# A feed-forward kernel with a fast matrix product: a pair's fourth product moves into the next pair's run, and the rows follow sooner

### What does this kernel compute?

```python
Wi_b, Wo_b = Wi[expert_idx], Wo[expert_idx]              # 8 x (512 x 2048), 8 x (2048 x 512)
h = gelu(einsum('bsh,bhi->bsi', x, Wi_b) + bi_b)         # x: 8 x 512 x 512, f32
o = einsum('bsi,bih->bsh', h, Wo_b) + bo_b
r = o + x
y = (r - mean(r)) * rsqrt(var(r) + 1e-12) * g_b + be_b
# rotation: (y0, y1) by theta, (y2, y3) by phi
out = stack([y0*ct + y1*st, -y0*st + y1*ct, y2*cp + y3*sp, -y2*sp + y3*cp])
```

### What does the change do?

The fourth product of a pair leaves its place between two row tiles and stands in the next pair's run, behind the fifth product (only a batch's last pair keeps it behind its own rows). The upper tile always has bank 0, the side sums bank 2, and the lower tiles take banks 1 and 3 in turn. Behind a run come the rows of the former pair's lower tile and of this pair's upper tile. ScalarE activates the former lower tile between the copies of fifth and partial; VectorE makes its h_low after the weight sums and ahead of upper_right, and low_w(t + 1) stands behind lower_right. The first batch's last half chunks, the close of a batch's rows, and the place of the angles' reduction and of the sines (now at the start) change too.

```diff
-        LOWER, SIDE = 1, 2
-        def upper(t):
-            return 0 if t % 4 == 0 else 3
+        UPPER, SIDE = 0, 2
+        def lower(t):
+            return 1 if t % 4 == 2 else 3
         def sum_bank(b, t):
-            if not in_pair(b, t):
-                return t % RING
-            return LOWER if t % 2 else upper(t)
+            if in_pair(b, t):
+                return lower(t - 1) if t % 2 else UPPER
+            if t < RING:
+                return t if is_first(b) else (SIDE, 3)[t]
+            return (3, SIDE, UPPER, 1)[t % RING]
...
-            def six_products(b, t):
+            def run(b, t):
...
-                product(upper(t), weights_in(b, t, 0), x_part(0, 0), onto=False).then_inc(first_summed, 1)
+                product(UPPER, weights_in(b, t, 0), x_part(0, 0), onto=False).then_inc(first_summed, 1)
...
                 product(SIDE, weights_summed(1), x_summed(1), onto=False).then_inc(fifth_summed, 1)
+                if t - 2 in pair_tiles(b):
+                    fourth_product(b, t - 2)
                 pe.wait_ge(seeded, n)
...
+            def rows_behind(b, t):
+                if t == direct_tiles(b):
+                    return (t - 1,) if is_first(b) else (0, 1, t)
+                if is_first(b) and t == RING + 2:
+                    return (t - 2, t - 1, t)
+                return (t - 1, t)
...
                 for t in pair_tiles(b):
-                    six_products(b, t)
-                    if is_first(b) and t == RING:
-                        add_tile(b, t - 1)
+                    run(b, t)
+                    if t + 2 in pair_tiles(b):
+                        for ready in rows_behind(b, t):
+                            add_tile(b, ready, first=(not is_first(b) and ready == 0))
+                    else:
+                        add_tile(b, t - 1, shares=range(SB // 2))
                         fourth_product(b, t)
-                        continue
-                    add_tile(b, t - LAG, first=(t == LAG))
-                    fourth_product(b, t)
-                    add_tile(b, t - 1)
+                        add_tile(b, t - 1, shares=range(SB // 2, SB))
...
                 if not last:
+                    close_rows(b, 0, (EARLY,))
                     for s in range(SB):
-                        close_rows(b, s, range(EARLY, TILES))
+                        if s + 1 < SB:
+                            close_rows(b, s + 1, (EARLY,))
+                        close_rows(b, s, (TILES - 1,))
...
             def seed_lower(b, t):
-                act.wait_ge(hidden_ready, TILES * b + t)
                 act.wait_ge(first_summed, nth(b, t))
-                act.copy(h_bank[:, LOWER, 0:HALF], h_bank[:, upper(t), 0:HALF]).then_inc(seeded, 1)
+                act.copy(h_bank[:, lower(t), 0:HALF], h_bank[:, UPPER, 0:HALF]).then_inc(seeded, 1)
...
                 act.copy(fifth[:], h_bank[:, SIDE, 0:HALF]).then_inc(fifth_copied, 1)
+                if t - 2 in pair_tiles(b):
+                    activate(b, e, t - 1)
                 act.wait_ge(sixth_summed, n)
...
+            act.dma_start(angle[:], angles.to_broadcast([P, BATCHES * 2])).then_inc(angle_landed, 16)
...
             high_x(0, range(1))
+            sines()
             high_w_in(0, 0, 1, first_landed)
...
                     if following and t + 2 < TILES:
                         sum_weights(*following)
+                    if t - 2 in pair_tiles(b):
+                        low_h(b, t - 1)
                     upper_right(b, t)
-                    low_w(b, t + 1)
-                    lower_right(b, t)
-                    low_h(b, t)
-                    early = is_first(b) and t == RING
+                    if not last_pair:
+                        lower_right(b, t)
                     if early:
                         low_w(b, t + LAG)
+                    else:
+                        low_w(b, t + 1)
+                    if last_pair:
+                        lower_right(b, t)
+                    low_h(b, t)
                     if following and t + 2 < TILES:
                         low_s(*following)
                     if not early:
                         low_w(b, t + LAG)
-                    low_h(b, t + 1)
+                    if last_pair:
+                        low_h(b, t + 1)
...
             dve.memset(zeros[:], 0.0).then_inc(zeros_ready, 1)
+            reduce_angles()
             low_x(0, range(1))
```

More of the change, by code:

```diff
@@ L87, in build @@
         table_loader = sb("table_loader", [P, 1], F32)
+        sine_loader = sb("sine_loader", [P, 1], F32)
         expert = sb("expert", [1, BATCHES], I32)
@@ L307, in _ @@
                 sp.dma_start(w_raw[:, t, WI:], weights[e_first, t][:, WI:]).then_inc(w_landed[t], 16)
-            sp.dma_start(angle[:], angles.to_broadcast([P, BATCHES * 2])).then_inc(angle_landed, 16)
             load_batch(0, None)
@@ L378, in six_products @@
                 pe.wait_ge(hidden_ready, TILES * b + t - 1)
-                product(upper(t), weights_in(b, t, 0), x_part(0, 0), onto=False).then_inc(first_summed, 1)
+                product(UPPER, weights_in(b, t, 0), x_part(0, 0), onto=False).then_inc(first_summed, 1)
                 if is_first(b) and t == RING:
                     add_tile(b, t - LAG)
-                pe.wait_ge(t_split, 2 * b + 1)
+                if t == direct_tiles(b):
+                    pe.wait_ge(t_split, 2 * b + 1)
                 pe.wait_ge(s_split, n)
                 product(SIDE, weights_summed(1), x_summed(1), onto=False).then_inc(fifth_summed, 1)
+                if t - 2 in pair_tiles(b):
+                    fourth_product(b, t - 2)
                 pe.wait_ge(seeded, n)
-                product(upper(t), weights_in(b, t, 1), x_part(1, 0)).then_inc(hidden_summed, 1)
-                product(LOWER, weights_summed(2), x_summed(2)).then_inc(sixth_summed, 1)
+                product(UPPER, weights_in(b, t, 1), x_part(1, 0)).then_inc(hidden_summed, 1)
+                product(lower(t), weights_summed(2), x_summed(2)).then_inc(sixth_summed, 1)
                 pe.wait_ge(fifth_copied, n)
@@ L391, in six_products @@
                 pe.wait_ge(partial_copied, n)
-                pe.wait_ge(t_split, 2 * b + 2)
-                product(LOWER, weights_summed(3), x_summed(3)).then_inc(seventh_summed, 1)
+                if t == direct_tiles(b):
+                    pe.wait_ge(t_split, 2 * b + 2)
+                product(lower(t), weights_summed(3), x_summed(3)).then_inc(seventh_summed, 1)
             def fourth_product(b, t):
@@ L397, in fourth_product @@
                 pe.wait_ge(lower_right_ready, nth(b, t))
-                product(LOWER, weights_in(b, t + 1, 1), x_summed(4)).then_inc(hidden_summed, 1)
+                product(lower(t), weights_in(b, t + 1, 1), x_summed(4)).then_inc(hidden_summed, 1)
+            def rows_behind(b, t):
+                if t == direct_tiles(b):
+                    return (t - 1,) if is_first(b) else (0, 1, t)
+                if is_first(b) and t == RING + 2:
+                    return (t - 2, t - 1, t)
+                return (t - 1, t)
             def first_group():
@@ L424, in first_group, with chunk @@
                         pe.matmul(h_bank[:, t, :], w_low[:, t, cols], x_high[:, k, :], start=False, stop=False)
[L425 to L433, removed]
+                def chunk(t, k):
+                    cols = slice(k * P, (k + 1) * P)
+                    return three_products(h_bank[:, t, :], (w_high[:, t, cols], w_low[:, t, cols]),
+                                          (x_high[:, k, :], x_low[:, k, :]), False, k == KC - 1)
+                k = KC // 2
+                pe.wait_ge(x_split, k + 1)
+                pe.wait_ge(wi_split, k + 2)
+                for t in range(LAG):
+                    chunk(t, k)
+                pe.wait_ge(x_split, KC)
+                pe.wait_ge(wi_split, KC + 1)
+                for t in range(LAG):
+                    chunk(t, KC - 1).then_inc(hidden_summed, 1)
+                for t in range(LAG, RING):
+                    chunk(t, k)
+                    chunk(t, KC - 1).then_inc(hidden_summed, 1)
             def add_share(b, t, s, first, last):
@@ L439, in add_share, with add_tile @@
                                       tuple(w[:, WI:] for w in weights_of), first, last)
-            def add_tile(b, t, first=False):
+            def add_tile(b, t, first=False, shares=range(SB)):
                 pe.wait_ge(h_split, TILES * b + t + 1)
@@ L446, in add_tile @@
                     pe.wait_ge(w_split, t + 1)
-                for s in range(SB):
+                for s in shares:
                     if first and not is_first(b):
@@ L451, in add_tile @@
                     mm = add_share(b, t, s, first, False)
-                mm.then_inc(tile_used, 1)
+                if s == SB - 1:
+                    mm.then_inc(tile_used, 1)
             def close_rows(b, s, tiles):
@@ L458, in close_rows @@
```

(84 more changed lines are left out.)

### Where does the old version spend its time?

One profiled execution on the slowest core, in us unless ns is written; L12 is line 12 of the kernel. 1 busy time (PEld: TensorE's weight loads), 2 busy tenths in 40 slices (PEclk: granted clock), 3 DMA queues, 4 the chain that ended last, 5 costly groups with the idle time before them and its releaser, 6 DMA issues.

```text
span 697.1 us, 12632 instructions
## 1 busy us (share of the span) xinstructions
PE 687.8 (99%) x4037; PEld 607.1 (87%) x4037; DVE 579.8 (83%) x973; ACT 464.6 (67%) x752; POOL 78.2 (11%) x132
## 2 busy tenths in 40 slices
PE   8999999999999999999999999999999999999996
PEld 5889888998898988989889988899889899899884
DVE  5877598897987979988798887988889888888767
ACT  5776767658676576666776577675677666776661
POOL 0100003200041000500004000130001300013002
PEclk9999999999999999999999999999999999999999
DMA  7863245734457244573446634464354653357401
GB/s 220 299 151 120 92 150 202 163 121 131 148 204 173 97 150 150 195 171 109 140 137 208 183 105 151 137 195 164 117 169 156 164 165 116 106 184 185 131 16 60
DMA packets 37001, 105.23 MB, mean 151 GB/s; under 512 B 4082, under 2 KB 6258, under 8 KB 35954
## 3 DMA queue, kind: packets, MB, share of 16 engines
q1 hardware_dynamic: 32082, 96.03, 40.3%
q0 software_dynamic: 4608, 8.39, 8.2%
q10 hardware_dynamic: 288, 0.52, 0.2%
HBM read 96.54 MB, written 8.39 MB: 151 GB/s over the span
## 4 chain that ended last, share of the span: by engine, by line
PE 94%; DVE 1%; ACT 1%; DMA 1%; SPq 1%; POOL 1%; issue 1%; POOLq 0%; ACTq 0%; DVEq 0%
PE row_bank L326 16%; PE row_bank L327 16%; PE row_bank L328 16%; PE h_bank L347 13%; PE h_bank L348 13%; PE h_bank L349 12%; PE h_bank L326 3%; PE h_bank L328 3%; PE h_bank L327 3%; DMA w_raw<-weights_dram 1%; ACT squares L565 0%; DVE result L813 0%; DVE rows L784 0%; POOL var_eps L1017 0%; SPq L290 0%
## 5 line engine op out<-in xcount | busy, mean ns | idle before, releaser
L326 PE MATMUL row_bank<-w_high,h_high 128*128 128x512 f32 x504 | 197.3, 391 | 0.0
L327 PE MATMUL row_bank<-w_low,h_high 128*128 128x512 f32 x504 | 197.2, 391 | 0.0
L328 PE MATMUL row_bank<-w_high,h_low 128*128 128x512 f32 x504 | 196.2, 389 | 0.0
L714 DVE TENSOR_TENSOR w_low<-w_raw,w_high 128x1024 fp32r<-128x1024 f32 x122 | 135.0, 1107 | 35.7 <-ACT w_high L516 35.6
L516 ACT CAST w_high<-w_raw 128x1024 fp32r<-128x1024 f32 x122 | 116.5, 955 | 14.1 <-PE row_bank L328 14.0
L523 ACT ACTIVATE hidden<-h_bank,bias 128x512 f32<-128x512 f32 x128 | 87.8, 686 | 41.8 <-DVE h_bank L770 25.6
L328 PEld LDWEIGHTS row_bank<-w_high,h_low 128*128 128x128 f32 x504 | 94.7, 188 | 20.5
L326 PEld LDWEIGHTS row_bank<-w_high,h_high 128*128 128x128 f32 x504 | 94.9, 188 | 16.6
L327 PEld LDWEIGHTS row_bank<-w_low,h_high 128*128 128x128 f32 x504 | 94.9, 188 | 15.7
L720 DVE TENSOR_TENSOR h_low<-hidden,h_high 128x512 fp32r<-128x512 f32 x126 | 87.0, 691 | 19.1 <-ACT h_high L529 18.6
L347 PE MATMUL h_bank<-t_high,s_high 128*128 128x256 f32 x318 | 90.8, 286 | 0.4 <-DVE s_low L740 0.2
(11 more groups left out here) (126 smaller groups left out, 1249.7 us busy)
## 6 DMA issues: line engine op xcount, KB each, us to landing
w_raw<-weights_dram SPq DMA_DIRECT2D x124, 512.0 KB, 3.3
x_residual<-x_rows_dram SPq DMA_DIRECT2D x8, 1024.0 KB, 5.4
x_residual<-params_dram POOLq DMA_DIRECT2D x32, 256.0 KB, 6.8
out_dram<-result SPq DMA_DIRECT2D x32, 256.0 KB, 3.9
x_raw<-xT_dram SPq DMA_DIRECT2D x30, 256.0 KB, 4.0
param<-params_dram SPq DMA_DIRECT2D x8, 512.0 KB, 6.1
w_raw<-weights_dram SPq DMA_DIRECT2D x7, 256.0 KB, 5.2
x_raw<-xT_dram ACTq DMA_DIRECT2D x2, 256.0 KB, 3.3
```

Source lines behind the costliest of these rows:

```text
L326: pe.matmul(bank, s_high, m_high, start=first, stop=False)
L327: pe.matmul(bank, s_high, m_low, start=False, stop=False)
L328: return pe.matmul(bank, s_low, m_high, start=False, stop=last)
L714: dve.tensor_tensor(low[:, part], w_raw[:, t % RING, part], as_f32(high[:, part]), ALU.subtract).then_inc(w_split, 1)
```

### How fast was the old version?

| | |
|---|---|
| median of three runs | 699.19 us |
| the profiled execution's own time | 698.8 us |
| its span | 697.1 us |
| TensorE matmul busy | 687.8 us (99%), 4037 matmuls |
| TensorE weight load busy | 607.1 us (87%) |
| VectorE busy | 579.8 us (83%) |
| ScalarE busy | 464.6 us (67%) |
| GpSimd busy | 78.2 us (11%) |
| DMA | 105.23 MB, 151 GB/s over the span |
| granted TensorE clock, mean | 0.998 |
| chain that ended last | TensorE 94%; VectorE, ScalarE, DMA, SyncE's queue, GpSimd, issue 1% each |

### Did it help?

Change in run time: +2.7%.

The changed kernel takes 717.81 us (median of six runs, 716.15 to 720.26) beside 699.2 us before: a ratio of 1.0267, 95% interval 1.0251 to 1.0283. It is 18.6 us slower.

The account below looks back on a forecast made before the run. The prediction took TensorE to bound the kernel. Gains of 2.7 us (seed's copy) and 0.5 us (w_low waits), less 0.5 us at the start, made 2.7 us less: 696.5 us, 80% range 693.5 to 702.5 us.

Parts of the forecast that it names:

- TensorE bounds the kernel; no more than about 5 us can come back: Middle batches: TensorE is busy throughout and its matmuls keep number and width, so the gain is at most about 5 us.
- The seed's copy will be covered: 2.7 us: Second product of each of 53 pairs: its first matmul no longer waits 0.05 us for ScalarE's copy, 2.7 us gained.
- The weight loads' waits on w_low move; I count on 0.5 us less: Ten places where weight loads wait for w_low, 3.0 us in all: VectorE's new order moves them, 0.5 us gained.
- The strongest way to slower: Weight sums wait for a load; sums and h_low hold TensorE 1.5 us in seven batches: 706 us; slower 0.27.
- The angles and sines at the start may cost 0.5 us: Kernel start: angles' reduction ahead of the first x split and sines ahead of the first weight split cost about 0.5 us.

### Why was the prediction wrong?

**The main cause.** The change made the kernel 18.6 us slower because it left VectorE's in-order work no room at two places of every batch but the first, where TensorE then stands idle. At the batch's start TensorE waits 10.6 us in all for w_low, the low part of a weights tile, since one of the rotation's tables on ScalarE (by_sine, 1.40 us) and the last pair's later fourth product pushed the casts of the next x back. In the pair of tile 8, in mid-batch, it waits 9.1 us in all for h_low, the low part of a hidden tile, which stands in VectorE's queue behind sums of weights whose load is slowed by GpSimd's accumulating DMAs (they add the output bias to the residual). Moving that table to an earlier pair took the waits on w_low to 2.9 us and the time from 717.81 to 710.45 us; leaving out the DMAs took those on h_low to nothing and the time to 705.62 us; both in one kernel gave 698.35 us, beside 698.63 us for the old kernel without the same DMAs. That the later fourth product makes the 2.9 us that stay is read from the traces alone (the last activation comes 1.1 us later by it, and 0.7 us were to spare); no run put it back.

**"TensorE bounds the kernel; no more than about 5 us can come back."** Right, but it bounded the gain alone. An engine that is busy all the time says that each wait is covered, not by how much: before, in one batch, VectorE's chain behind the late load ended at 226.94 us, with TensorE's next run (the half-size products of a pair) at 227.00.

**"The seed's copy will be covered: 2.7 us."** Right, in size and mechanism. The seed is ScalarE's copy of a pair's first sum, on which TensorE's later products wait. The matmuls that open a product of whole weights fell from 300 to 286 ns on average, 3.0 us less, and all of it in the second product, which stood behind the copy (336 to 280 ns). This gain is real; 21.7 us of waits outweighed it.

**"The weight loads' waits on w_low move; I count on 0.5 us less."** This step failed worst. It took ten waits of at most 0.3 us for all that w_low could cost. Those ten stood ahead of other runs, and they did go; but waits of 1.5 us came at each batch's start, where before there was none: 14.0 us of the weight loads' waits in place of 3.0, and TensorE itself idle for 10.6. The prediction looked at one pair in mid-batch and not at the batch's start, though the diff touches it: the last pair's rows were reordered around its fourth product, and the sines' table moved behind the last activation. The trace before showed half of the sum: w_low ended at 183.62 us and the run began at 184.35, 0.7 us of slack, and the table that moved takes 1.40 us. The whole shift, measured after, was 2.3 us.

**"The strongest way to slower: the weight sums wait for a load, h_low behind them holds TensorE 1.5 us once a batch, 10 us."** This step failed too, by its place: the mechanism was right, and the prediction gave it as a rival and kept it out of the sum. The waits came to 9.1 us; that this is so near 10 us is in part luck, as the seven range from 0.54 to 2.20 us. The trace before showed the load late and the sums ending 0.78 us after the run's end, with h_low to follow; the diff brought the load no earlier but issued it 1.18 us later, so this belonged in the likeliest case. With it alone in the sum the forecast would have been 706 us; the other wait makes the rest.

**"The angles and sines at the start may cost 0.5 us."** Not shown. The first run began at 24.2 us for 23.8, but over the profiles of the changed kernel and its variants it began between 23.3 and 25.1 us, and over those of the old order between 23.3 and 23.8 us.

**What made the late load count.** The Trainium skill, "DMA: Bandwidth & Descriptors", section "Issuing engines are not separate DMA queues", says that DMAs of the scalar, sync and gpsimd engines all run on the same 16 engines and interleave. The trace agrees: in the stretch with the accumulating DMAs the weights loads landed after 7.8 us in the median, without them after 3.8 us. But that load was late before, too. The traces show two things that the new order adds. The load is issued later: SyncE issues it when VectorE has split the tile whose slot it takes, the diff puts that split behind two other steps (h_low of the former lower tile and the sum of this one's right half), and the issue comes 3.8 us ahead of the run in place of 5.0 in each of the seven batches, while the time from issue to the sums is the same (8.1 us on average in both). And the chain behind it has 0.6 us more work (226.54 to 233.94 us, for 220.17 to 226.94). How the loss divides between these is not settled: rows of older tiles behind the run gained 1.0 us alone, since the wait went to the next run's w_low; h_low behind the sums in the old kernel, where the load was still issued 5.1 us ahead, cost 1.3 us alone; h_low ahead of the sums in that pair, beside the table's move and the older rows, changed nothing (710.2 for 710.29 us), since ScalarE's h_high then held the chain about as late. No run put the earlier issue back into the new order with the DMAs kept.

### What carries over to other kernels?

Before reordering work around a full engine, measure slack, not waits: for each late producer, a DMA above all, the time from its landing to the moment its last consumer is due, and do so at the batch's seams too, not only in a middle pair. Work put behind a DMA's wait on an in-order engine inherits that wait (h_low's input was cast by 225.45 us, and it ran at 228.01, behind sums that waited 3.48 us for a load). Work put ahead of what releases a load delays the load as well (here by 1.18 us). Work that stands between the last activation and the next batch's first cast is paid by the whole chain behind it. A rival that the trace before already shows half happening belongs in the sum.

### What did the runs show of the hardware?

Accumulating DMAs from GpSimd are dear for the engines they share: over the whole execution after the change, 8.39 MB on the software queue took 7.9% of the DMA engines' span and 96.02 MB on the hardware queue 39.6%, which is 0.94% against 0.41% for each MB.

The granted clock can fall behind such a wait. In the profile of the changed kernel with the table of the sines scaled in an earlier pair, TensorE waited 2.40 us and 1.78 us for h_low, and within 1 us of the end of each the granted clock fell: it was 0.52 of full speed from 229.7 to 232.7 us and 0.53 from 318.3 to 321.5 us. There matmuls of 512 columns began every 0.43 us in place of 0.23, which is the lower of the clock's two levels (1.2 and 2.4 GHz), and about 2.9 us were lost (15 matmuls, 0.2 us each). The wait's length alone does not decide it: in the same profile the clock stayed at 1.00 behind a wait of 1.79 us, and in the changed kernel's behind waits of 2.03 and 2.20 us.
